# Engines that go on at the last stop, POOL factors for the first retention rows, identity matmuls in the last pairs, gate matching ahead of the first products

## The chip, the core and the metric

One core of a Trainium2 chip runs the whole kernel as one launch. Its engines are TensorE (PE, with PEld for its weight loads), VectorE (DVE), ScalarE (ACT), GpSimd (POOL) and SyncE (SP, which issues transfers). The metric is the device time of one execution in microseconds, the median of several runs.

## The reference

The reference is a decoder of two layers on `x` of shape (2, 1024, 256) in float32, that is 2048 rows of 256. Each layer has three blocks, each with a layer norm ahead of it and its result added to `x`:

```python
x = x + _L0_attn_ref(_layernorm(x), ...)            # softmax attention, 16 heads of 16
x = x + _L0_xattn_ref(_layernorm(x), ctx, ctx, ...) # cross attention to 64 context rows
x = x + _L0_ffn_ref(_layernorm(x), ...)             # 8 experts, top 2, capacity 640, gated
x = x + _L1_attn_ref(_layernorm(x), ...)            # retention with decay, group norm
x = x + _L1_xattn_ref(_layernorm(x), ctx, ctx, ...) # cross attention
x = x + _L1_ffn_ref(_layernorm(x), ...)             # 8 experts, top 2, relu, no capacity
```

The routing of an expert block takes the softmax of the logits, the two best experts of each row and their normalised gates. At layer 0 each expert keeps its 640 heaviest rows.

## The kernel before

The kernel writes out the program of each engine by hand, as one straight order per engine; engines wait for each other at semaphores only. The rows lie in `xr` as 16 tiles of 128, and the cross attention takes them in 8 pairs (`NP`). `of(layer, u)` numbers the pairs over both layers.

`pe_cross` is PE's order for a cross attention. In step `i` it does the scores of pair `i`, turns the probabilities of pair `i - 1` (`turn_probs`, L941), does the logits of pair `i - 3` (L931), weighs the values of pair `i - 1` (L952, L959), multiplies by the output weights (L808) and turns the normed rows of pair `i - 2` (L800). In the last steps (`i == NP` and on) there are no new scores, so that PE follows ACT's exponentials and the DVE's normalising (which starts at L707) step by step. `keep_going(pe, n, bank)` issues n matmuls of the identity with itself (L886), whose result nobody reads; before, 8 and 10 of them stand in step `NP`.

`meet(eng, n)` is a stop for all engines: the engine drains, adds to `barrier` and waits until it stands at `MET[n]`. Stop 4 lies between the cross attention and the experts of layer 1. There DVE, ACT, PE, POOL and SP all wait for 13, the arrival of all five. SP then issues the loads of the biases of layer 1's experts, and `m_w2` counts them and the output weights.

After the stop, `dve_route1` picks the two best experts of each row. PE helps with counts (`pe_count`, L1176, and `pe_before`) and then, in `pe_ids` (L1203), matches slots with row numbers by 32 matmuls, of which the second 16 wait for a second half of a mask (L1143). From its result the DVE makes row numbers (L1149 on), with which POOL fetches rows from memory. `pe_gates` (L1210) matches gates in the same way, once `dve_gates` has made its marks (L1166). At layer 0 the same steps stand in `pe_route0`, and 28 identity matmuls run between `pe_ids` and the turn of the first rows (L1329); at layer 1 it is 18.

`pe_experts1` works through 39 row tiles (`NX`). `body(j, ...)` does the hidden product of tile j + 1 (L1510), the turn of tile j + 2 (L1519, copied by ACT at L1540) and the output product of tile j (L1527). `steps1` calls it twice with parts left out to get going; PE gives it `begun`, which is `pe_gates`, and which stands after both of these calls.

`dve_retention`, `act_retention`, `pool_retention` and `pe_retention` are the retention of layer 1. The rows come back from memory in three parts `BACK` = tiles 0 to 1, 2 to 7 and 8 to 15. For the first part the DVE makes mean and variance (L481) and then, in `factors`, the inverse root by a shift and three Newton steps, and the shift of the norm (`nmr`, L1755). ACT norms the rows with these (L1705), PE turns them (L1597). PE issues 40 identity matmuls ahead of that turn. For the other parts `begin_factors` on the DVE does only the aggregate, and `finish_factors` on POOL does four operations (L766 to L769), among them a power of -0.5. `x_fia` counts these handings over, which is why its later counts shift by one in the change.

Of the kernel before, what the change touches and what calls it, by code (L numbers as in the profile page):

```python
# [11 lines left out]
ALU = mybir.AluOpType  # L12
# [7 lines left out]
NP = NT // 2  # L20
# [47 lines left out]
def decoder(nc, x_in, ctxT, mask0, mask1, w, out):  # L68
    ctx = ExitStack()
    with ctx:  # L70
# [29 lines left out]
        mv = sb("mv", [P, NT, 2])  # L100
        nv = sb("nv", [P, 4, NT])
        nmr = sb("nmr", [P, NT])
# [342 lines left out]
        def meet(eng, n):  # L445

            eng.drain().then_inc(barrier, 1)
            eng.wait_ge(barrier, MET[n])

        def follow(eng, n):  # L450

# [457 lines left out]
        def pe_cross(pe, layer, left=None):  # L909
            def turn_prev(u):  # L910
                pe.wait_ge(x_lo.sem, x_lo.upto(u - 5))
                pe_turn(pe, O_all[:, 2 * u:2 * u + 2, :], x_ta)

            def project_prev(u):
                pe.wait_ge(x_oa.sem, x_oa.upto(u))
                pe.wait_ge(x_ra.sem, x_ra.upto(u - 1))
                if u == 1:
                    pe.wait_ge(h_no.sem, h_no.upto(B * H - 1))
                pe_out_rows(pe, oT1, woA, OWN, x_wa)

            def turn_out(u, U):
                pe.wait_ge(x_xn2.sem, x_xn2.upto(U))
                pe.wait_ge(x_qe.sem, x_qe.upto(of(layer, min(u + 3, NP - 1))))
                pe.wait_ge(x_lo.sem, x_lo.upto(U - 1))
                pe_turn(pe, O_all[:, 2 * u:2 * u + 2, :], x_td)

            def logits(U):
                pe.wait_ge(x_xt2.sem, x_xt2.upto(U))
                for j in range(2):
                    for k in range(KC):  # L930
                        ins = pe.matmul(ps[:, TURN, j * E:j * E + E], xT[:, 1, k, j * P:j * P + P], rw[:, k, :],  # L931
                                        start=(k == 0), stop=(k == KC - 1))
                ins.then_inc(x_lg.sem, 1)

            def turn_probs(U, j):
                pe.wait_ge(x_e.sem, x_e.upto(U, j + 1))
                for r in range(2):
                    pe.wait_ge(x_pe.sem, x_pe.upto(U, 2 * j + r - 1))
                    for g in range(4):
                        h = 8 * r + 2 * g  # L940
                        ins = pe.transpose(ps[:, 2 + r, g * P:g * P + P],  # L941
                                           pr[:, j, h:h + 2, :].rearrange("p e k -> p (e k)"), ident[:])
                    ins.then_inc(x_pt.sem, 1)

            def weigh(u, U):
                pe.wait_ge(x_pe.sem, x_pe.upto(U))
                pe.wait_ge(x_no.sem, x_no.upto(U - 1))
                pe.wait_ge(x_rb.sem, x_rb.upto(U - 1))
                for m in range(KC):
                    for g in range(4):  # L950
                        blk = 4 * (g // 2) + 2 * m + g % 2
                        pe.matmul(ps[32 * g:32 * g + 32, SUM, 0:2 * P],  # L952
                                  ones_bd[:, m, :, :, :].rearrange("p r n e -> p (r n e)"), prT[:, blk, :],
                                  start=(m == 0), stop=(m == KC - 1))
                for m in range(KC):
                    for g in range(4):
                        blk = 4 * (g // 2) + 2 * m + g % 2
                        f = m * P + 32 * g
                        ins = pe.matmul(ps[32 * g:32 * g + 32, OUT, m * 256:m * 256 + 256], Vbd[:, u // 4, f:f + 32],  # L959
                                        prT[:, blk, :], start=True, stop=True)  # L960
                ins.then_inc(x_av.sem, 1)

            for i in range(-2, NP + 3):
                U = of(layer, i)
                if layer == 1 and i == -1:
                    pe.wait_ge(x_cr.sem, x_cr.upto(layer))
                if here(i) and (layer, i) != (0, 0):
                    pe_scores(pe, i, U, 0)
                if here(i - 1):
                    turn_probs(U - 1, 1)  # L970
                if here(i - 3):
                    logits(U - 3)
                if here(i - 1):
                    weigh(i - 1, U - 1)
                if layer == 0 and 0 < i + 2 < NP:
                    turn_prev(i + 2)
                if left and i == 0:
                    left()
                if layer == 1 and 0 < i + 1 < NP:
                    pe_turn_in(pe, layer, i + 1)  # L980
                if here(i):
                    pe_scores(pe, i, U, 1)
                if layer == 0 and 0 < i + 2 < NP:
                    project_prev(i + 2)
                if layer == 0 and 0 < i + 1 < NP:
                    pe_turn_in(pe, layer, i + 1)
                if layer == 1 and here(i + 1):
                    pe_queries(pe, U + 1, TURN)
                if here(i):
                    turn_probs(U, 0)  # L990
                if layer == 0 and 0 < i + 1 < NP:
                    pe_queries(pe, U + 1, TURN)
                if i == NP:
                    keep_going(pe, 8, 0)
                if here(i - 1):
                    pe.wait_ge(x_no.sem, x_no.upto(U - 1))
                    pe_out_rows(pe, oT, xw["o"], OUT, x_wo)
                if here(i - 2):
                    turn_out(i - 2, U - 2)
                if i == NP:  # L1000
                    keep_going(pe, 10, 0)
                if layer == 0 and i == NP + 1:
                    pe_bias(pe)
# [184 lines left out]
        def pe_route0(pe):  # L1188
            for i in range(1, STEPS + 1):
                pe.wait_ge(r_rhs, i)  # L1190
                pe.matmul(ps[:, 0, 0:3 * E], onesb[:], c24b[:].rearrange("p n e -> p (n e)"), start=True, stop=True)\
                  .then_inc(r_sum, 1)
            pe_count(pe, STEPS + 1)
            pe_before(pe, STEPS + 2)
            pe_before(pe, STEPS + 3)
            pe_ids(pe, STEPS + 4, 0)

        def pe_ids(pe, n, layer):
# [285 lines left out]
        def steps1(body, eng, begun=None):  # L1484

            body(-2, 2, False, False, True)
            body(-1, 3, False, True, True)
            if begun:
                begun()
                eng.wait_ge(m_w2, 48)  # L1490
            with eng.Fori(0, NX // 4) as i:
                for s in range(4):
                    body(4 * i + s, s, True, True, True)
            for s in range(3):
                body(NX - 3 + s, s, True, s < 2, s < 1)
# [252 lines left out]
        def dve_retention(v, c):  # L1748
# [1 line left out]
                v.wait_ge(g_back[n], 16)  # L1750
                c(row_stats(v, BACK[n][0], BACK[n][1] - BACK[n][0]))

            def factors(t0, t1):
                norm_factors(v, c, t0, t1)
                v.scalar_tensor_tensor(out=nmr[:, t0:t1], in0=mv[:, t0:t1, 0], scalar=-1.0, in1=nv[:, 0, t0:t1],  # L1755
                                       op0=ALU.mult, op1=ALU.mult).then_inc(e_fa.sem, 1)

            def masked(t, m):
                v.wait_ge(e_s.sem, e_s.upto(t))
                v.wait_ge(e_av.sem, e_av.upto(t - 1))  # L1760
# [60 lines left out]
            v.memset(spaced[:].rearrange("p s j a d -> p (s j a d)"), 0.0).then_inc(e_w, 1)  # L1821
            dve_set_up(v, c, 1)
            rows_back(0)
            factors(*BACK[0])
            rows_back(1)
            v.wait_ge(e_dt, 1)
            for i in range(-1, NT):
# [59 lines left out]
        def pool_retention(pool, c):  # L1887
# [15 lines left out]
            def bias_in(t):  # L1903
                pool.wait_ge(e_ln.sem, e_ln.upto(t))
                pool.tensor_tensor(xr[:, t, :], xr[:, t, :], bias_row, ALU.add).then_inc(e_b.sem, 1)

            pool.wait_ge(e_w, 3)
            for i in range(-1, NT):
                if on(i + 1):
                    rotated(i + 1)  # L1910
                if i == 1:
                    pool.wait_ge(x_fia.sem, x_fia.upto(NP + 1))
                    finish_factors(pool, c, *BACK[2], e_fa)
                if i == 10:
                    pool.wait_ge(x_fia.sem, x_fia.upto(NP + 2))
                    finish_factors(pool, c, 0, TB, x_fa)
                if on(i + 1):
                    queries(i + 1)
# [2 lines left out]
                if on(i + 1):  # L1921
                    bias_in(i + 1)
                if i == -1:
                    pool.wait_ge(x_fia.sem, x_fia.upto(NP))
                    finish_factors(pool, c, *BACK[1], e_fa)
            pool.wait_ge(x_fia.sem, x_fia.upto(NP + 3))
            finish_factors(pool, c, TB, NT, x_fa)

        @block.sync
# [124 lines left out]
        def _(act):  # L2054
# [59 lines left out]
            meet(act, 3)  # L2114
            act_retention(act)
            act_cross(act, c, 1)
            meet(act, 4)
            act.wait_ge(r_sub, 2)
            act.activation(pe_[:], pe_[:], ACT.Exp).then_inc(r_exp, 1)
            act_low(act, 1)  # L2120
# [3 lines left out]
        def _(v):  # L2124
# [112 lines left out]
            meet(v, 3)  # L2237
            scale_last, add_last = dve_retention(v, c)
            dve_cross(v, c, 1, scale_last, add_last)
            meet(v, 4)  # L2240
            dve_route1(v, c)
            dve_experts1(v, c)

# [1 line left out]
        def _(pe):  # L2245
# [149 lines left out]
            pe.wait_ge(x_ld, X_LOADS[1])  # L2395
            pe_context(pe, 1)
            pe_cross(pe, 1, pe_retention(pe))
            meet(pe, 4)
            pe_count(pe, STEPS + 6)
            pe_before(pe, STEPS + 7)  # L2400
            pe_ids(pe, STEPS + 8, 1)
            keep_going(pe, 18, 4)
            pe_experts1(pe)
# [64 lines left out]
```

## Time and profile before

| | us |
|---|---|
| median of the runs | 1695.9 |
| lowest and highest run | 1692.51, 2061.8 |
| profiled execution | 1686.07 |
| its span, first to last instruction | 1684.2 |

| engine | busy us | share of the span |
|---|---|---|
| PE | 1544.4 | 92% |
| PEld | 1101.4 | 65% |
| DVE | 964.7 | 57% |
| ACT | 580.6 | 34% |
| POOL | 398.9 | 24% |

The span divides roughly into attention of layer 0 (to some 490 us), its cross attention (to 596 us), routing (to 660 us) and experts (to 1088 us), the retention (from there to some 1240 us), the cross attention of layer 1 (to 1357 us), its routing (to 1384 us) and its experts. A busy share over the whole span says little about any one of these. The granted clock of PE, a column of the table of windows, is 1.00 at 2.4 GHz and 0.50 at 1.2 GHz; a number between is a mean over both.

### The profile page before, as it was taken

What the parts mean: (1) busy time and instruction counts of PE and PEld (TensorE: products, weight loads), DVE (VectorE), ACT (ScalarE), POOL (GpSimd) and SP (SyncE); (2) the same over time, 40 slices, a digit from 0 to 9 for tenths busy, and PEclk for the clock granted to TensorE, in tenths of its full rate; (3) what the DMA queues carried; (4) which work ended last, traced back from release to release, by engine and by line L of the source; (5) the groups of instructions that cost most, each with busy time, mean ns of one, the idle gap of its engine ahead of it and who ended that gap; (6) DMA issues with size and microseconds to landing.
All of it is one profiled execution on the core that took longest, in us unless ns stands there. A gap on an engine that the chain in (4) does not pass through costs nothing. (4 is left out here: it accounts for less than half of the span.)

```text
span 1684.2 us, 31497 instructions
## 1 busy us (share of the span) xinstructions
PE 1544.4 (92%) x10753; PEld 1101.4 (65%) x10754; DVE 964.7 (57%) x1755; ACT 580.6 (34%) x1133; POOL 398.9 (24%) x545
## 2 busy tenths in 40 slices
PE   6999999999989816999999999999989959999996
PEld 5734343434457615777777777766657649999995
DVE  7678888888779775121111211278889754444443
ACT  3277777777745501111111111033346510000000
POOL 2000000000122103133312111156642113333331
PEclk9999999999999967999999999999999979999998
DMA  2112221111411111134422331110034126666674
GB/s 76 38 44 61 64 60 42 46 43 46 164 33 39 51 45 40 18 97 107 105 60 56 97 91 16 23 44 2 2 97 142 51 101 182 184 187 182 172 180 117
DMA packets 89079, 134.91 MB, mean 80 GB/s; under 512 B 17569, under 2 KB 66081, under 8 KB 88833
## 3 DMA queue, kind: packets, MB, share of 16 engines
q1 hardware_dynamic: 73824, 113.05, 21.4%
q0 software_dynamic: 15168, 20.72, 7.7%
q8 instruction: 54, 0.88, 0.2%
q14 instruction: 33, 0.26, 0.1%
HBM read 98.00 MB, written 20.84 MB: 71 GB/s over the span
## 5 line engine op out<-in xcount | busy, mean ns | idle before, releaser
L2189 DVE TENSOR_REDUCE mx<-ps 128x1 f32<-128x1024 f32 x256 | 300.3, 1215 | 59.0 <-PE ps L2284 59.0
L1347 PE MATMUL ps<-xTe,wide 128*128 128x320 f32 x1024 | 277.4, 433 | 1.6 <-issue 1.1
L1347 PEld LDWEIGHTS ps<-xTe,wide 128*128 128x128 f32 x1024 | 194.3, 190 | 82.1 <-issue 1.3
L1416 DVE TENSOR_TENSOR hTe<-prT,ps 128x320 f32<-128x320 f32 x128 | 62.4, 488 | 213.5 <-ACT prT L1388 206.5
L2087 ACT ACTIVATE wide<-ps 128x512 f32<-128x512 f32 x256 | 139.0, 598 | 65.1 <-PE ps L2293 65.1
L2087 ACT ACTIVATE turns_of_use<-ps 128x512 f32<-128x512 f32 x256 | 139.3, 600 | 59.0 <-PE ps L2293 58.9
L2293 PE MATMUL ps<-QS,KS 99*128 99x512 bf16 x512 | 153.8, 381 | 0.7 <-ACT turns_of_use L2087 0.3
L1510 PEld LDWEIGHTS ps<-xw_all,w1t 128*128 128x128 f32 x1248 | 145.3, 192 | 2.6 <-ACT xw_all L1540 0.7
L1510 PE MATMUL ps<-xw_all,w1t 128*128 128x128 f32 x1248 | 145.8, 275 | 0.5 <-ACT xw_all L1540 0.5
L1388 ACT ACTIVATE prT<-ps 128x320 f32<-128x320 f32 x128 | 55.9, 437 | 261.8 <-PE ps L1347 254.1
L1527 PE MATMUL ps<-wide,hTm 128*128 x624 | 141.0, 379 | 0.0
L1355 PE MATMUL ps<-wide,hTe 128*128 128x256 f32 x640 | 140.6, 379 | 0.0
L2284 PE MATMUL ps<-KS,QS 96*128 96x512 bf16 x512 | 135.1, 379 | 1.3 <-DVE mx L2189 0.5
L1355 PEld LDWEIGHTS ps<-wide,hTe 128*128 128x128 f32 x640 | 121.1, 190 | 17.0
L1222 POOL DMA_INDIRECT sums_of<-pr,put x40 | 62.4, 1559 | 276.7 <-DVE pr L1422 276.7
L1527 PEld LDWEIGHTS ps<-wide,hTm 128*128 128x128 f32 x624 | 115.6, 190 | 14.2
L1540 ACT COPY xw_all<-ps 128x256 f32<-128x256 f32 x39 | 14.5, 372 | 266.6 <-PE ps L1519 266.6
L2293 PEld LDWEIGHTS ps<-QS,KS 99*128 99x128 bf16 x512 | 49.6, 97 | 84.0 <-ACT wide L2087 27.1
L1222 POOL DMA_INDIRECT sums_of<-xw_all,put x39 | 61.8, 1585 | 173.0 <-DVE xw_all L1563 169.9
L2034 POOL TENSOR_TENSOR mpart<-zeros,mx 128x8 bf16<-128x8 f32 x32 | 6.4, 199 | 389.5 <-DVE mx L2189 389.5
L1422 DVE TENSOR_SCALAR pr<-ps,gates 128x256 f32<-128x256 f32 x40 | 19.4, 484 | 123.6 <-PE ps L1355 123.6
L1560 DVE TENSOR_TENSOR xw_all<-ps,b2s 128x256 f32<-128x256 f32 x39 | 16.6, 425 | 120.1 <-PE ps L1527 120.1
(313 smaller groups left out, 2285.8 us busy)
## 6 DMA issues: line engine op xcount, KB each, us to landing
w1t<-in_L_ffn_w SPq DMA_DIRECT2D x39, 1024.0 KB
wide<-in_L_ffn_gate_weight SPq DMA_DIRECT2D x8, 1024.0 KB
wide<-_L_ffn_ff_pre_act_weight SPq DMA_DIRECT2D x8, 1024.0 KB
wide<-L_ffn_ff_post_act_weight SPq DMA_DIRECT2D x8, 1024.0 KB
wide<-in_L_ffn_w SPq DMA_DIRECT2D x1, 8192.0 KB, 27.2
QS<-wide SPq DMA_DIRECT2D x192, 32.0 KB, 2.0
KS<-wide SPq DMA_DIRECT2D x192, 32.0 KB, 2.0
VS<-V_all SPq DMA_DIRECT2D x32, 128.0 KB, 2.1
```

The lines of the kernel that those rows point to most:

```text
L1222: return pool.indirect_dma_start(out=sums_of[layer], out_offset=bass.IndirectOffsetOnAxis(ap=put[:, j:j + 1], axis=0), in_=src, in_offset= ...
L1347: ins = pe.matmul(ps[:, 3 + 2 * (q % 2) + n, 0:HC], wt[:, k, f * P:f * P + P], xTe[:, k, hf * HC:hf * HC + HC], start=(k == 0), stop=(k == ...
L1355: ins = pe.matmul(ps[:, 7 - r % 2, 0:D], hTe[:, g, r * P:r * P + P], post_w(s)[:, g, :], start=(g == 0), stop=(g == F // P - 1))
L1388: act.activation(sgt[:, q % 2, :], ps[:, 3 + 2 * (q % 2), 0:HC], ACT.Silu).then_inc(f_a.sem, 1)
L1416: v.tensor_tensor(hTe[:, f, hf * HC:hf * HC + HC], sgt[:, q % 2, :], ps[:, 4 + 2 * (q % 2), 0:HC], ALU.mult).then_inc(f_m.sem, 1)
L1422: v.tensor_scalar(yrow[:, r, :], ps[:, 7 - r % 2, 0:D], gates[:, bass.ds(5 * e + r, 1)], None, ALU.mult).then_inc(f_ye.sem, 1)
L1510: ins = pe.matmul(ps[:, 1 + 2 * (1 - s) + q, f * P:f * P + P], w1t[:, 1 - s, k, (4 * q + f) * P:(4 * q + f) * P + P], xTm[:, 1 - s, k, :], ...
L1527: ins = pe.matmul(ps[:, 5 + s, 0:D], hTm[:, s, g, :], w2s[:, bass.ds(e, 1), g, :].rearrange("p e d -> p (e d)"), start=(g == 0), stop=(g = ...
L2087: act.activation(PT[q // 8][:, q % 8, :], ps[:, EB[16 * hh + q], :], ACT.Exp).then_inc(h_e.sem, 1)
L2189: v.tensor_reduce(mx[:, s, t:t + 1], ps[:, 2 * (t % 2):2 * (t % 2) + 2, :], AX.XY, ALU.max).then_inc(h_rm.sem, 1)
L2284: ins = pe.matmul(ps[:, 2 * (t % 2) + q, :], QS[0:96, sl, t * P:t * P + P], KS[0:96, sl, q * 512:q * 512 + 512], start=True, stop=True)
L2293: pe.matmul(ps[:, EB[step], :], KS[0:99, sl, q // 2 * P:q // 2 * P + P], QS[0:99, sl, q % 2 * 512:q % 2 * 512 + 512], start=True, stop=True)\
```

## The change

Three engines (DVE, ACT and PE) no longer wait at stop 4: `leave` drains and adds to the barrier without waiting. SP and POOL wait as before. The factors of the first two retention tiles are made by POOL with `finish_factors`, after the DVE's aggregate, and `factors` goes. Identity matmuls are added: 7 ahead of the last pair's second turn of probabilities (after a wait that frees PSUM bank 2), 3 behind the logits of step `NP + 1`, 2 ahead of the last logits (layer 1 alone), 12 ahead of `pe_ids` at both layers and 20 behind `leave`. In `steps1`, `begun` (for PE the matching of gates) and the wait for the output weights stand ahead of the first hidden product.

```diff
+        def leave(eng):
+
+            eng.drain().then_inc(barrier, 1)
+
@@ pe_cross
                 if here(i) and (layer, i) != (0, 0):
                     pe_scores(pe, i, U, 0)
+                if i == NP:
+                    pe.wait_ge(x_pe.sem, x_pe.upto(U - 1, 1))
+                    keep_going(pe, 7, 2)
                 if here(i - 1):
                     turn_probs(U - 1, 1)
+                if layer == 1 and i == NP + 2:
+                    keep_going(pe, 2, 0)
                 if here(i - 3):
                     logits(U - 3)
+                if i == NP + 1:
+                    keep_going(pe, 3, 0)
                 if here(i - 1):
                     weigh(i - 1, U - 1)
@@ pe_route0
             pe_before(pe, STEPS + 3)
+            keep_going(pe, 12, 4)
             pe_ids(pe, STEPS + 4, 0)
@@ steps1
             body(-2, 2, False, False, True)
-            body(-1, 3, False, True, True)
             if begun:
                 begun()
                 eng.wait_ge(m_w2, 48)
+            body(-1, 3, False, True, True)
@@ dve_retention
-            def factors(t0, t1):
-                norm_factors(v, c, t0, t1)
-                v.scalar_tensor_tensor(out=nmr[:, t0:t1], in0=mv[:, t0:t1, 0], scalar=-1.0, in1=nv[:, 0, t0:t1],
-                                       op0=ALU.mult, op1=ALU.mult).then_inc(e_fa.sem, 1)
             rows_back(0)
-            factors(*BACK[0])
+            begin_factors(v, *BACK[0], x_fia)
             rows_back(1)
@@ pool_retention
+            pool.wait_ge(x_fia.sem, x_fia.upto(NP))
+            finish_factors(pool, c, *BACK[0], e_fa)
             pool.wait_ge(e_w, 3)
...
@@ act, then vector
-            meet(act, 4)
+            leave(act)
...
-            meet(v, 4)
+            leave(v)
@@ tensor
-            meet(pe, 4)
+            leave(pe)
+            keep_going(pe, 20, 4)
             pe_count(pe, STEPS + 6)
             pe_before(pe, STEPS + 7)
+            keep_going(pe, 12, 4)
             pe_ids(pe, STEPS + 8, 1)
             keep_going(pe, 18, 4)
             pe_experts1(pe)
```

## Rows read from the trace of the kernel before

**Rows 1.** Chain of waits of the whole span, at layer 1's first products (start us, us, what)
```profile
1383.34 0.45 PE ps L1519 x2
...
1383.81 0.38 ACT xw_all L1540
...
1384.24 3.84 PE ps L1510 x32
...
1388.29 1.68 PE ps L1210 x32
```

**Rows 2.** The drains at the fourth stop by line, and the DVE's first routing operation in the timeline
```profile
L447 POOLq DRAIN  x1: 6465/6465/6465, 1352.5 to 1352.5; - x1
...
L447 DVEq DRAIN  x1: 214/214/214, 1356.7 to 1356.7; - x1
...
1358.95 0.29 DVE L1014 TENSOR_REDUCE tk<-lg 128x16 f32<-128x128 f32 x1 [2.10 <-POOLq L447]
```

**Rows 3.** Windows (us, busy of each engine, PE clock granted, DMA share, GB/s), layer 1's end
```profile
1336.00:1337.00 1.00, 0.00 (x0) 0.00 (x0) 1.00 (x2) 0.42 (x1) 0.00 (x0) 1.00 0.00 0
...
1337.70:1344.40 6.70, 6.70 (x49) 4.49 (x49) 0.65 (x4) 2.62 (x5) 1.28 (x4) 0.53 0.24 80
```

**Rows 4.** Timeline, last pair of layer 1 (start us, us, engine line op, out<-in, [idle<-releaser])
```profile
1337.69 1.65 PE L941 MATMUL ps<-ident,pr 128*128 128x128 f32 x8 [2.31 <-ACT pr L608]
...
1344.49 0.45 DVE L707 STREAM_TRANSPOSE zt<-ps 128x256 f32<-128x256 f32 x1 [3.43 <-PE ps L959]
```

**Rows 5.** Timeline, the same two steps at layer 0
```profile
581.04 1.09 PE L941 MATMUL ps<-ident,pr 128*128 128x128 f32 x8 [2.37 <-ACT pr L608]
...
584.91 0.45 DVE L707 STREAM_TRANSPOSE zt<-ps 128x256 f32<-128x256 f32 x1 [1.78 <-PE ps L959]
```

**Rows 6.** Timeline, the last logits of layer 0 and of layer 1
```profile
595.33 1.03 PE L931 MATMUL ps<-rw,xT 128*128 128x8 f32 x8
...
1354.93 1.71 PE L931 MATMUL ps<-rw,xT 128*128 128x8 f32 x8 [0.68 <-ACT xT L596]
```

**Rows 7.** Timeline, PE's count at layer 1's routing
```profile
1366.26 0.17 PE L1176 MATMUL ps<-c8b,onesb 128*128 128x8 bf16 x1 [9.62 <-DVE tb L1433]
```

**Rows 8.** Timeline, row numbers and first turn of layer 0's experts
```profile
648.14 2.35 DVE L1143 TENSOR_TENSOR O_all<-iota_b,prT 128x2048 bf16<-128x2048 bf16 x2
...
649.41 2.38 PE L1203 MATMUL ps<-O_all 128*128 128x80 bf16 x32 [6.82 <-DVE O_all L1143]
...
651.59 8.31 PE L886 MATMUL ps<-ident 128*128 128x128 f32 x56
...
659.74 0.82 PE L1329 MATMUL ps<-ident,xe 128*128 128x128 f32 x6
...
664.79 1.84 PE L1210 MATMUL ps<-O_all 128*128 128x120 bf16 x32
```

**Rows 9.** Timeline, row numbers and gate marks of layer 1's experts
```profile
1376.58 5.43 PE L886 MATMUL ps<-ident 128*128 128x128 f32 x36
...
1377.24 0.20 DVE L1149 TENSOR_SCALAR row<-ps 128x40 f32<-128x40 f32 x1 [0.42 <-DVE exi L1454]
...
1379.24 4.29 DVE L1166 TENSOR_TENSOR O_all<-xn,gate 128x1280 bf16<-128x1280 bf16 x3
```

**Rows 10.** Timeline, start of the retention
```profile
1090.56 9.09 PE L886 MATMUL ps<-ident 128*128 128x128 f32 x80
...
1095.89 0.25 DVE L481 BATCH_NORM_AGGREGATE mv<-stats 128x2 f32<-128x6 f32 x2
...
1098.88 0.60 ACT L1705 ACTIVATE xn<-xr,nmr,nv 128x256 f32<-128x256 f32 x1 [28.57 <-DVE nmr L1755]
...
1099.54 0.44 PE L1597 MATMUL ps<-ident,xn 128*128 128x128 f32 x2
```

**Rows 11.** Timeline, POOL's factors of the last pair, first operation and who waits
```profile
1350.85 0.19 POOL L766 TENSOR_TENSOR nv<-mv,eps 128x2 f32<-128x2 f32 x1 [10.97 <-DVE mv L682]
...
1352.45 1.09 ACT L569 ACTIVATE O_all<-xr,nmr,nv 128x256 f32<-128x256 f32 x2 [2.48 <-POOL nmr L769]
```

More of the change, by code:

```diff
@@ L1911, in pool_retention @@
                 if i == 1:
-                    pool.wait_ge(x_fia.sem, x_fia.upto(NP + 1))
+                    pool.wait_ge(x_fia.sem, x_fia.upto(NP + 2))
                     finish_factors(pool, c, *BACK[2], e_fa)
                 if i == 10:
-                    pool.wait_ge(x_fia.sem, x_fia.upto(NP + 2))
+                    pool.wait_ge(x_fia.sem, x_fia.upto(NP + 3))
                     finish_factors(pool, c, 0, TB, x_fa)
@@ L1923, in pool_retention @@
                 if i == -1:
-                    pool.wait_ge(x_fia.sem, x_fia.upto(NP))
+                    pool.wait_ge(x_fia.sem, x_fia.upto(NP + 1))
                     finish_factors(pool, c, *BACK[1], e_fa)
-            pool.wait_ge(x_fia.sem, x_fia.upto(NP + 3))
+            pool.wait_ge(x_fia.sem, x_fia.upto(NP + 4))
             finish_factors(pool, c, TB, NT, x_fa)
```

## The prediction

> **What bounds the kernel now.** I read the chain of waits first. From 1384 us to the end it is TensorE (PE) at the experts of layer 1, one product after another at the full clock, and nothing of the change lies there except the order of its first products [rows 1]. So the change can only move the moment at which that stretch begins, and a gain ahead of it counts in full as long as nothing in between is held by something else. Next I read the timelines of the four short stretches that the diff touches, with the granted clock by window. In each of them small steps of PE, DVE, ACT and POOL follow each other and no engine is full: they are chains of latencies, in which PE often stands idle and then works on at half its clock (1.2 instead of 2.4 GHz).
>
> **The three engines at the fourth stop.** The DVE has its last logits, sits idle for 2.10 us and starts routing at 1358.95 us, released by POOL: POOL's drain there runs 6.465 us from 1352.5 us, the DVE's own only 0.214 us [rows 2]. With `leave` the DVE, ACT and PE add to the barrier and go on, so of the 2.10 us only the drain remains: **1.9 us** gained (bounds 1.7, if a little of the semaphore's way stays, and 1.9). The DVE's first operation reads only logits that it wrote itself, and the exponential of ACT waits for the DVE, so neither needs POOL. SP and POOL still meet. What queues behind them is SP's issue of the two bias loads and POOL's first fetch; the fetch waits for slots that come some 20 us later, and the biases are awaited by PE at 1384 us or later [rows 1, 2]. Both stay hidden.
>
> **Identity matmuls in the last pairs.** In layer 1, PE waits 2.31 us for the last probabilities; at 1336 to 1337 us it does nothing, at full clock still, and from 1337.70 to 1344.40 us the granted clock is 0.53 of full: the fall came with the work that followed the idle time [rows 3, 4]. The same step runs in layer 0 after 2.37 us of idling without a fall [rows 5]. That gives the price: from the start of the turned probabilities (L941) to the DVE's next step (L707) it is 1344.49 - 1337.69 = 6.80 us at layer 1, and 584.91 - 581.04 = 3.87 us at layer 0. The change puts 7 identity matmuls into that wait. A call of 40 stands as 80 instructions in 9.09 us [rows 10], two to a matmul and 0.114 us each, so 7 take 14 x 0.114 = 1.6 us and end inside the 2.31 us; they wait for the first copy of the pair's earlier half, which ACT does long before. If they hold the clock, **2.9 us** is gained (bounds 0 and 2.9). The 3 and the 2 further on do the same for the last logits: 8 matmuls in 1.71 us at layer 1 against 1.03 us at layer 0, **0.7 us** (bounds 0 and 0.7) [rows 6]. They cover 0.7 and 0.5 us in front of waits for ACT; with that cover gone they would cost as much. At layer 0 nothing is to be had in this execution, since its clock held.
>
> The 20 after `leave` are 40 instructions: 4.6 us at full clock, 9.1 us at half. PE's next need, the count, came 9.62 us after its last matmul [rows 7], of which the 1.9 us above go, leaving 7.7 us. At full clock they are hidden; wholly at half clock they would hold the count up by 1.4 us. I take 0, as the last logits now run at full clock.
>
> **Identity matmuls ahead of the row numbers.** At layer 0 PE idles 6.82 us ahead of the matching (L1203); 12 more identity matmuls are 24 instructions, 2.7 us at full and 5.5 us at half clock, and hidden either way [rows 8]. The matching then may run at full clock. Its second 16 wait for the DVE's mask, ready at 648.14 + 2.35 = 650.49 us, and end at 649.41 + 2.38 = 651.79 us: 1.3 us. The wider matching of gates took 1.84 us for 32 at full clock, so 0.92 us for 16: **0.4 us** (bounds 0 and 0.4). It passes on to the fetch of rows; the 28 identity matmuls behind are done sooner too and no longer end just at the turn of the rows, as they do at 659.7 us [rows 8]. At layer 1 the DVE ends its own expert table (released by itself, 0.42 us idle ahead of L1149) about when PE ends, so I take 0 of the same 0.4 us [rows 9].
>
> **POOL's power for the first retention rows.** The DVE's thirteen small operations between the aggregate (ends 1095.89 + 0.25 = 1096.14 us) and ACT's normalising (1098.88 us) take 2.7 us. POOL's four took 1352.45 - 1350.85 = 1.6 us elsewhere, with some 0.1 us to hand over [rows 10, 11]. So ACT starts about 1.0 us sooner. But the next step, PE's turn at 1099.54 us, stands behind 80 identity instructions that started at 1090.56 us and run 9.09 us, to 1099.65 us by the model of their ends. With those as cover gone the term would be 1.0 us; with them it is **0.1 us** (bounds 0 and 1.0, nearest to 0, since PE's program order does not change).
>
> This is also where a rule speaks against the change. The Trainium skill, "GPSIMD Engine Reference", section 3.1, says that elementwise work should stay on the DVE, as POOL took 4497 ns where the DVE took 2293 ns. The rows differ, because one power takes the place of eleven of the operations. By the rule, op for op, the term would be a loss, given under the rivals.
>
> **Gates ahead of the first products.** PE first turns row tile 0 (ends 1383.79 us), waits 0.45 us for ACT's copy, multiplies for 3.8 us, turns tile 1, and then matches the gates for 1.68 us [rows 1]. Moved ahead, the matching fills the 0.45 us. But in its old place it covered ACT's copy of tile 1, and that wait of about 0.45 us now stands open. Net **0** (bounds -0.45 and +0.45). The gate marks end at 1379.24 + 4.29 = 1383.53 us, 0.26 us before they are needed [rows 9]; DVE and rows move together, so this margin stays. The wait for the output weights that moves along is long met.
>
> **Sum.** 1.9 + 2.9 + 0.7 + 0.4 + 0.1 + 0 = 6.0 us off. Against the profiled execution's own 1686.07 us (span 1684.2 us) that is 1680.1 us; the timed runs stand higher, with a median of 1695.9 us, and I move that by the same amount: **1689.9 us**.
>
> **Rivals.** *The identity matmuls do not hold the clock.* Then the 2.9, 0.7 and 0.4 us fall away and 2.0 us are left: 1693.9 us. For it: the clock fell with only 2.31 us idle, and 14 instructions leave part of that. Against: layer 0 held with 2.37 us idle [rows 5].
>
> *Layer 0 gains too.* The two layers differ after equal idling, so the fall is not the same every time; where layer 0 loses the clock in the timed runs of before, its 2.9 and 0.7 us come on top: 9.6 us, 1686.3 us.
>
> *Slower: half clock in the first products.* Where the matching runs at full clock, the identity matmuls behind it end sooner. At layer 1, 36 instructions took 5.43 us [rows 9]; at 0.114 us they take 4.1 us, and the idle time until the rows land grows from 1383.34 - 1382.01 = 1.3 us to about 2.7 us, more than the 2.31 us after which the clock fell. At layer 0 the 56 take 6.4 instead of 8.31 us, leaving about 1.9 us. A half-clock stretch like that of [rows 3] (6.70 us at 0.53) loses 6.70 x 0.47 = 3.1 us of work, at both places 6.3 us: slower than before by 0.3 us, 1696.2 us. It decides once such stretches lose more than 6.0 us together.
>
> *POOL is slow at the first factors.* Twice the DVE's 2.7 us instead of 1.6 us would bring ACT 2.7 us later, past the cover: 1689.9 + 0.1 + 2.7 = 1692.7 us. [rows 11] speaks against it. This is what the skill's rule of the section named above would make of it.
>
> **How the numbers follow.** Chances: forecast 0.5, clock not held 0.2, layer 0 too 0.14, half clock in the first products 0.1, slow POOL 0.03, all else 0.03. The likeliest gives 1689.9 us. Two timed runs of before, 1692.51 and 1695.9 us, lie 3.4 us apart; a median can move by that. The range goes from 1686.3 - 3.4 = 1682.9 to 1693.9 + 3.4 = 1697.3 us, rounded out to 1682.5 and 1697.5 us; within it the forecast's own is 1686.5 to 1693.3 us. A measurement of this kernel tells about 2% (34 us) from no change, and every case lies inside that: faster 0.01, same 0.97, slower 0.02, these tails for what I have not seen.
>
> **What would show it.** After: the DVE's first routing operation starts 0.2 to 0.3 us behind its last logits; L941 to L707 takes 3.9 us in both layers and the last logits 1.0 us, at full clock; the retention's first turn still stands right behind identity matmuls; between the first products of layer 1 one wait of about 0.45 us has changed its place. The prediction is wrong if the granted clock falls to half after the fetch of the rows, if the count waits for identity matmuls, or if POOL's four operations end later than the DVE's did.

## The result, and the profile after

The changed kernel takes 1686.31 us (median of 19 runs) against 1693.73 us (19 runs of the kernel before beside it): a ratio of 0.9962, 95% interval 0.9953 to 0.9972, which is 6.4 us less (4.7 to 8.0). The two medians lie 7.4 us apart; the ratio is an estimate of its own over all the runs but one, a run of before at 2061.8 us that lies far outside the others. Forecast were 6.0 us less and 1689.9 us. By the 2% of the measure this is "same".

The profiled executions differ by far less: 1683.6 us of span after, 1684.2 us before. The gain is there, but the profiled execution of after comes 4.2 us late to its first products, in code that the change does not touch:

| start, us | before | after | difference |
|---|---|---|---|
| first products of layer 0 | 14.37 | 18.58 | +4.21 |
| last pair of layer 0 | 581.04 | 585.89 | +4.85 |
| first turn, experts of layer 0 | 659.74 | 664.44 | +4.70 |
| first turn, retention | 1099.54 | 1104.46 | +4.92 |
| last pair of layer 1 | 1337.69 | 1342.72 | +5.03 |
| DVE takes the last logits | 1356.68 | 1358.08 | +1.40 |
| DVE's first routing operation | 1358.95 | 1358.40 | -0.55 |
| POOL's first fetch of rows | 1378.90 | 1377.87 | -1.03 |
| PE turns row tile 0 | 1383.34 | 1382.67 | -0.67 |
| end | 1684.2 | 1683.6 | -0.60 |

So 5.45 us (4.85 + 0.60) were gained between the last pair of layer 0 and the end, and two short stretches hold all of it: 3.63 us in the last pair of layer 1 and its logits, 1.95 us at the stop. Together that is 5.58 us; the rest of the way lost 0.13 us. Timeline of the changed kernel at the last pair of layer 1 (start us, us, engine, line, operation, in brackets the idle time ahead and its releaser):

```profile
1340.25 1.73 PE L890 MATMUL ps<-ident 128*128 128x128 f32 x14
1342.72 1.09 PE L945 MATMUL ps<-ident,pr 128*128 128x128 f32 x8 [0.75 <-ACT pr L612]
...
1346.60 0.45 DVE L711 STREAM_TRANSPOSE zt<-ps 128x256 f32<-128x256 f32 x1 [1.78 <-PE ps L963]
...
1356.99 1.06 PE L935 MATMUL ps<-rw,xT 128*128 128x8 f32 x8 [0.23 <-ACT xT L600]
```

The same stretch by windows (us, busy of PE, PEld, DVE, ACT, POOL, granted clock, DMA share, GB/s):

```profile
1342.70:1346.50 3.80, 3.78 (x49) 2.77 (x49) 0.69 (x4) 2.61 (x5) 1.29 (x4) 1.00 0.01 2
```

These answer to [rows 3, 4, 6]. The seven identity matmuls take 1.73 us and leave 0.75 of the 2.31 us idle; the clock stays at 1.00 where it was 0.53, and L945 to L711 takes 3.88 us instead of 6.80. The last logits take 1.06 us instead of 1.71.

The stop, as in [rows 2], in the drains by line (count, then shortest, median and longest duration in ns, first and last start in us):

```profile
L447 POOLq DRAIN  x1: 6465/6465/6465, 1354.5 to 1354.5; - x1
```

And in the timelines of the DVE and of PE:

```profile
1358.08 0.17 DVE L734 TENSOR_TENSOR lg<-ps,rb 128x16 f32<-128x16 f32 x1 [3.39 <-PE ps L935]
1358.40 0.29 DVE L1025 TENSOR_REDUCE tk<-lg 128x16 f32<-128x128 f32 x1
...
1358.15 4.73 PE L890 MATMUL ps<-ident 128*128 128x128 f32 x40
1365.56 0.18 PE L1187 MATMUL ps<-c8b,onesb 128*128 128x8 bf16 x1 [2.69 <-DVE c8b L1444]
```

POOL's drain is as long as before, and nobody but SP waits for it. Routing starts 0.32 us behind the last logits (before: 2.27 us). The 20 identity matmuls run at full clock and end 2.69 us ahead of the count [rows 7].

Row numbers and first products ([rows 8, 9, 1]), timelines of PE at layer 0, and of DVE and PE at layer 1:

```profile
654.24 2.38 PE L1215 MATMUL ps<-O_all 128*128 128x80 bf16 x32 [2.47 <-DVE O_all L1154]
656.43 6.96 PE L890 MATMUL ps<-ident 128*128 128x128 f32 x56
664.44 0.88 PE L1341 MATMUL ps<-ident,xe 128*128 128x128 f32 x6 [1.06 <-POOLq L1250]
...
1375.95 0.18 DVE L1466 CAST exi<-exf 128x39 int32<-128x39 f32 x1
1376.20 0.20 DVE L1160 TENSOR_SCALAR row<-ps 128x40 f32<-128x40 f32 x1
...
1382.67 0.44 PE L1531 MATMUL ps<-ident,rows 128*128 128x128 f32 x2 [1.70 <-POOLq L1280]
1382.95 1.84 PE L1222 MATMUL ps<-O_all 128*128 128x120 bf16 x32
1384.63 3.79 PE L1522 MATMUL ps<-xw_all,w1t 128*128 128x128 f32 x32
1388.26 0.38 PE L1531 MATMUL ps<-ident,rows 128*128 128x128 f32 x2
1389.35 3.83 PE L1522 MATMUL ps<-xw_all,w1t 128*128 128x128 f32 x32 [0.71 <-ACT xw_all L1552]
```

At layer 0 the twelve identity matmuls end 2.47 us ahead of the matching, the granted clock is 0.50 in it, and it takes 2.38 us as before. At layer 1 the DVE's idle time ahead of L1160 has gone (0.07 us instead of 0.42). The gate marks stand ahead of the first hidden products, and a wait for ACT's copy has moved from ahead of row tile 0 (0.45 us) to ahead of row tile 1 (0.71 us).

The start of the retention ([rows 10]):

```profile
1095.53 9.09 PE L890 MATMUL ps<-ident 128*128 128x128 f32 x80
...
1100.84 0.25 DVE L686 BATCH_NORM_AGGREGATE mv<-stats 128x2 f32<-128x6 f32 x2
...
1102.97 0.60 ACT L1717 ACTIVATE xn<-xr,nmr,nv 128x256 f32<-128x256 f32 x1 [27.69 <-POOL nmr L773]
1104.46 0.38 PE L1609 MATMUL ps<-ident,xn 128*128 128x128 f32 x2
```

ACT starts 1.88 us behind the aggregate instead of 2.74, but PE's turn stands 8.93 us behind the start of the identity matmuls, as before (8.98).

### The profile page after: what moved, and what is told of

Its sections match the earlier page's. It is cut to its first block and busy times, and to the rows that moved or that the text cites. A ratio compares the mean times of both kernels' runs of the same rounds, so it can differ in the third digit from the quotient of the medians.

```text
span 1683.6 us, 31752 instructions
## 1 busy us (share of the span) xinstructions
PE 1555.7 (92%) x10885; PEld 1113.3 (66%) x10886; DVE 966.4 (57%) x1742; ACT 580.6 (34%) x1133; POOL 400.3 (24%) x549
```

## The experiments

The theory: the stop and the last pairs of both layers make the gain, the stop because POOL's drain held routing up, the pairs because PE lost half its clock there in many executions; the other parts bring next to nothing. The rivals: the drain can be avoided in another way; the pairs bring little in the median, since the clock falls only now and then; the POOL factors or the gates carry part of it.

### The parts alone

`e1_leave`, the kernel before with only the stop changed:

```diff
+        def leave(eng):
+            eng.drain().then_inc(barrier, 1)
-            meet(act, 4)
+            leave(act)
...
-            meet(v, 4)
+            leave(v)
...
-            meet(pe, 4)
+            leave(pe)
```

> The kernel before with one part of the change: DVE, ACT and PE go on at stop 4 (no identity matmuls with it). My theory: the last logits of layer 1 to the DVE's first routing operation falls from 2.27 us (1356.68 to 1358.95 us) to about 0.3 us, and PE's count moves up by as much; the time falls by 1.9 us, ratio 0.9989. Rival: the wait only moves on, as POOL or SP come late for the row fetch or the biases; then the 1.9 us come back before the first turn of rows and the ratio is 1.000.

Measured: 0.9971 (0.9955 to 0.9987), 4.9 us less with an interval of 2.2 to 7.6 us. Routing starts 0.31 us behind the last logits. The step is as forecast; the time is more than the step. In this profiled execution PE lost the clock in the last pair of layer 0 and held it in layer 1, the other way round than in [rows 4, 5].

`e2_pairs`, with only the identity matmuls of the last pairs:

```diff
+                if i == NP:
+                    pe.wait_ge(x_pe.sem, x_pe.upto(U - 1, 1))
+                    keep_going(pe, 7, 2)
...
+                if layer == 1 and i == NP + 2:
+                    keep_going(pe, 2, 0)
...
+                if i == NP + 1:
+                    keep_going(pe, 3, 0)
```

> The kernel before with the identity matmuls of the last pairs alone (7, 3 and 2). My theory: the clock stays at full in the last pair of both layers; from the second turn of probabilities to the DVE's normalising it takes 3.9 us in both (before 6.80 us at layer 1 in its profile) and the last logits 1.0 us; the time falls by 3.6 us where only layer 1 had lost the clock and by up to 7.2 us where both had, ratio 0.9957 to 0.9979. Rival: the identity matmuls do not hold the clock; then the granted clock is half there as before, and the ratio is 1.000.

Measured: 0.9966 (0.9951 to 0.9981), 5.8 us less. The pairs take 3.88 us in both layers and the last logits 1.03 and 1.06 us. What follows the last logits in the DVE's timeline shows that their part is not passed on while the stop stands:

```profile
1359.69 0.17 DVE L730 TENSOR_TENSOR lg<-ps,rb 128x16 f32<-128x16 f32 x1 [3.44 <-PE ps L931]
1362.61 0.29 DVE L1021 TENSOR_REDUCE tk<-lg 128x16 f32<-128x128 f32 x1 [2.75 <-POOLq L447]
```

The logits come 0.65 us sooner than in [rows 6], and the DVE waits 2.75 us for POOL instead of 2.10.

`e3_gates`, with only the order of the gates changed, and `e4_pool`, with only POOL's factors:

```diff
-            body(-1, 3, False, True, True)
             if begun:
                 begun()
                 eng.wait_ge(m_w2, 48)
+            body(-1, 3, False, True, True)
```

```diff
-            factors(*BACK[0])
+            begin_factors(v, *BACK[0], x_fia)
...
+            pool.wait_ge(x_fia.sem, x_fia.upto(NP))
+            finish_factors(pool, c, *BACK[0], e_fa)
```

> The kernel before with the matching of gates ahead of the first products alone. My theory: the wait for ACT's copy of the first row tile (0.45 us) closes, and one for the copy of the second tile opens, 0.45 to 0.7 us ahead of the second hidden product; time the same, ratio 1.000 within its interval. Rival: the order saves the first wait without opening another, 0.45 us off, which only the profile can tell.

> The kernel before with POOL's factors for the first retention rows alone. My theory: ACT norms the first tile about 1.0 us sooner against the aggregate, but PE's turn of it still follows the 80 identity instructions; from the first of these to the turn 8.9 to 9.0 us as before (8.98 us), ratio 1.000. Rival, slow POOL: ACT starts later than the 2.7 us behind the aggregate that it needs with the DVE's factors, and the turn moves back by up to 2.7 us, ratio up to 1.0016.

Measured: 0.9999 (0.9988 to 1.0009) and 1.0007 (0.9994 to 1.0021). Neither shows any of the gain; by the intervals it is at most 2.0 us and 1.0 us. In `e3_gates` the wait ahead of the first hidden products is gone and one of 0.71 us stands ahead of the second. With POOL's factors ACT starts 1.87 us behind the aggregate, and the turn stays 8.93 us behind the start of the identity matmuls.

### The stop and its drain

`e10_stop` is the changed kernel with the stop back; `e11_drain` is the kernel before with one line more:

```diff
-            leave(act)
+            meet(act, 4)
...
-            leave(v)
+            meet(v, 4)
...
-            leave(pe)
+            meet(pe, 4)
```

```diff
             pool_experts0(pool)
+            pool.drain()
             follow(pool, 3)
```

> The changed kernel with the fourth stop as it was: ACT, DVE and PE wait there again for POOL's drain; all identity matmuls stay. Theory: POOL's drain is of fixed length (6.47 us from its last factors), so the last logits' earlier end cannot be used: from the last logits to the first routing operation 2.6 to 2.9 us again instead of 0.32 us, and the kernel 2.6 us slower than the changed one, about 0.9977 of the kernel before. Rival: the stop cost only what the drains show where the clock is full, and the 20 identity matmuls behind it make up for the rest: within 1 us of the changed kernel, 0.996.

> The kernel before with one more drain of POOL, put in ahead of its wait for the third stop. Theory A: the 6.47 us are what POOL's drain pays once for its indirect transfers of layer 0, so they are spent early, POOL's drain at the fourth stop is as short as the other engines' (under 0.3 us), the DVE's 2.10 us of idling there are gone and the kernel gains 1.9 us (ratio 0.9989), as leaving the stop does. Theory B: the drain at the fourth stop takes 6.47 us whatever went before on POOL, since it belongs to the factors that POOL computes just ahead of it: no gain, ratio 1.0000, and the idling stays above 2 us.

Measured: `e10_stop` 0.9977 (0.9963 to 0.9990), 0.0015 or 2.5 us above the changed kernel (-0.3 to 5.3 us, from the two half-widths put together); from the last logits to routing 2.93 us. `e11_drain` 0.9989 (0.9977 to 1.0001), 1.9 us less (-0.2 to 3.9). Both intervals hold zero: that the stop costs these microseconds is shown by the traces, and the times only agree with it. The drains of `e11_drain` by line, and behind them the DVE's timeline:

```profile
L2047 POOLq DRAIN  x1: 6465/6465/6465, 1097.0 to 1097.0; - x1
...
L447 POOLq DRAIN  x1: 40/40/40, 1354.5 to 1354.5; - x1
```

```profile
1359.33 0.17 DVE L730 TENSOR_TENSOR lg<-ps,rb 128x16 f32<-128x16 f32 x1 [4.96 <-PE ps L931]
1359.64 0.29 DVE L1014 TENSOR_REDUCE tk<-lg 128x16 f32<-128x128 f32 x1
```

Theory A holds in every figure of the trace: the 6465 ns are paid once, behind the indirect transfers of layer 0, hidden at 1097 us; the drain at the stop takes 40 ns although the same factors stand ahead of it, and routing starts 0.31 us behind the logits with the stop as it was. One drain at a place with nothing to hold up does the same for this step as leaving the stop. That the indirect transfers cause it, and not some other work of POOL in layer 0's experts, was not separated further; the drain of the second stop, which has none of them ahead, took 41 ns.

### The pairs, over many executions

`e9_no_pairs` is the changed kernel without the 7, 3 and 2 (the diff of `e2_pairs` the other way round).

> The changed kernel without the 7, 3 and 2 identity matmuls in the last pairs. Theory: in an execution in which PE loses the clock in the last pair of layer 1, L945 to L711 takes 6.8 us again and the last logits 1.7 us, 3.6 us more than the changed kernel's; where layer 0 loses it too, 3.6 us more again. Timed: between 1.5 and 7 us slower than the changed kernel, ratio to the kernel before 0.997 to 1.000. Rival: the clock is lost there only now and then, and the pairs bring under 1 us in the median: ratio 0.9965.

Measured: 1.0004 (0.9991 to 1.0017), 0.0042 or 7.1 us above the changed kernel. Windows within its two last pairs, layer 0 and layer 1:

```profile
586.20:593.10 6.90, 6.90 (x49) 4.69 (x49) 0.62 (x4) 2.54 (x5) 1.29 (x4) 0.51 0.22 76
1347.60:1353.50 5.90, 5.90 (x45) 3.69 (x44) 0.17 (x1) 2.27 (x4) 1.29 (x4) 0.50 0.28 93
```

Half clock in both. Each kernel has one profiled execution. With all of them side by side, those without these identity matmuls differ at these places, though their code there is the same, and those with them do not (us from the start of the last turned probabilities to the DVE's transpose, and of the last logits):

| | pair, layer 0 | logits, layer 0 | pair, layer 1 | logits, layer 1 |
|---|---|---|---|---|
| before | 3.87 | 1.03 | 6.80 | 1.71 |
| `e1_leave` | 7.10 | 1.72 | 3.87 | 1.87 |
| `e3_gates` | 5.29 | 1.03 | 6.92 | 1.88 |
| `e4_pool` | 6.76 | 1.03 | 6.67 | 1.45 |
| `e5_pool_short` | 6.93 | 1.72 | 6.59 | 1.27 |
| `e6_short` | 3.87 | 1.71 | 7.05 | 1.88 |
| `e9_no_pairs` | 7.01 | 1.72 | 6.64 | 1.38 |
| `e11_drain` | 3.88 | 1.03 | 3.87 | 1.87 |
| mean of these eight | 5.59 | 1.37 | 6.05 | 1.66 |
| the six with them (each) | 3.87 to 3.88 | 1.03 | 3.87 to 3.88 | 1.06 |

The differences of the means are 1.71, 0.34, 2.17 and 0.60 us, 4.8 us together. The steps between lose too when the clock is down (in `e6_short` 0.96 us between the transpose and the last logits of layer 0): over the whole way from the last turned probabilities, to the start of routing at layer 0 and to the DVE's last logits at layer 1, the means are 18.00 against 15.69 and 18.28 against 15.37 us, 5.2 us together. So the pairs are worth 4.8 to 5.2 us on average by the traces; 5.8 us (`e2_pairs`) and 7.1 us (`e9_no_pairs`) are what the timed runs give, both with intervals that hold this (3.2 to 8.3 us, and, from the two half-widths of 0.0010 and 0.0013 put together, 4.4 to 9.8 us).

### What covers POOL's factors

`e6_short` is the kernel before with fewer identity matmuls ahead of the retention, `e5_pool_short` the same with POOL's factors:

```diff
-            keep_going(pe, 20, TURN)
+            keep_going(pe, 8, TURN)
             for i in range(-2, NT):
```

> The kernel before with POOL's factors for the first retention rows, and with the second 20 of the 40 identity matmuls ahead of the retention cut to 8. Theory: these identity matmuls cover what POOL gains; with 24 fewer instructions (2.7 us) PE is free before ACT's normed rows come, the turn follows ACT, and stands about 1.0 us earlier behind the aggregate's end than in the same cut without POOL's factors: aggregate's end to ACT's normalising 1.88 us, to the turn 2.5 us. Rival: something else holds the turn (the drain of the stop, the query projection), and it stays 3.3 us behind the aggregate.

> The kernel before with the same cut of the identity matmuls (28 instead of 40 in all) and nothing else. Theory: the turn stood behind both the identity matmuls and ACT's normed rows, which end within 0.1 us of each other, so the cut alone gains nothing: aggregate's end to ACT 2.74 us, to the turn 3.4 us. Rival: the identity matmuls alone held the turn, and it comes up to 1 us sooner. If the clock falls in the wait that the cut opens, the first products of the retention run slower, in both kernels alike.

Measured: from the aggregate's end to the turn 2.53 us (1105.13 to 1107.66) with POOL's factors and 3.39 us (1102.48 to 1105.87) without; the cover was what held the 0.86 us back. But the cut itself costs: `e6_short` 1.0023 (1.0008 to 1.0039), `e5_pool_short` 1.0002 (0.9984 to 1.0021). PE's timelines, `e5_pool_short` first:

```profile
1107.66 0.44 PE L1597 MATMUL ps<-ident,xn 128*128 128x128 f32 x2 [1.78 <-ACT xn L1705]
1108.56 1.98 PE L1604 MATMUL ps<-wide,xT 128*128 128x512 f32 x4 [0.46 <-ACT xT L1710]
```

```profile
1105.87 0.44 PE L1597 MATMUL ps<-ident,xn 128*128 128x128 f32 x2 [2.68 <-ACT xn L1705]
1106.77 3.05 PE L1604 MATMUL ps<-wide,xT 128*128 128x512 f32 x4 [0.46 <-ACT xT L1710]
```

In `e6_short` the products behind 2.68 us of idling run at half clock (3.05 us), in `e5_pool_short` those behind 1.78 us at full clock (1.98 us). That is 1.1 us of the 3.9 us by which `e6_short` is slower; the rest was not found. Shortening the cover lost time, and POOL's factors on top of it brought the kernel back only to about where it had been.

### Attempts to go on

`e7_turn1` turns row tile 1 ahead of the first hidden products; `e8_ids` has 22 instead of 12 identity matmuls ahead of the matching of row numbers; `e12_more` has the first of these, and 16 ahead of the matching, 32 instead of 28 and 24 instead of 18 ahead of the rows:

```diff
-            body(-1, 3, False, True, True)
+            body(-1, 3, False, False, True)
+            body(-1, 3, False, True, False)
```

```diff
-            keep_going(pe, 12, 4)
+            keep_going(pe, 22, 4)
             pe_ids(pe, STEPS + 4, 0)
...
-            keep_going(pe, 12, 4)
+            keep_going(pe, 22, 4)
             pe_ids(pe, STEPS + 8, 1)
```

> The changed kernel with PE's turn of row tile 1 put ahead of the first hidden products of row tile 0. Theory: the turn and ACT's copy of tile 1 are then covered by the 3.79 us of hidden products, the 0.71 us of waiting ahead of the hidden products of tile 1 falls away, and the kernel gains 0.5 to 0.7 us over the changed one (ratio to the kernel before 0.9958). Rival: row tile 1 or its copy is late there, PE waits ahead of the hidden products of tile 0 instead, and nothing is gained (0.9962) or up to 1 us lost.

> The changed kernel with 22 instead of 12 identity matmuls ahead of the matching of row numbers, in both layers. Theory: the 12 end 2.5 us ahead of the matching at layer 0 and the clock falls again (0.50 granted, 2.38 us for 32 matmuls); 22 end about 0.2 us ahead of it, the clock holds, the second 16 take 0.9 instead of 1.3 us and the row numbers come 0.4 us sooner at layer 0, 0 to 0.3 us sooner at layer 1. Timed: 0.9958 to 0.9962. Rival: the identity matmuls run at half clock, end behind the DVE's mask and hold the matching up by 1 us or more.

> The changed kernel with the turn of row tile 1 ahead of the first hidden products, and with more identity matmuls in the idle stretches that are left: 16 instead of 12 ahead of the matching in both layers, 32 instead of 28 ahead of the first rows of layer 0, 24 instead of 18 ahead of those of layer 1. Theory: the first products lose the clock in some executions after the 1 to 3 us in which PE waits for the rows; shorter waits make this rarer. Against the changed kernel 0.5 to 0.7 us from the turn and up to 1.3 us from the clock: ratio to the kernel before 0.995 to 0.996, 32 matmuls of hidden products in 3.8 us and the matching of row numbers in 1.9 us. Rival: the added identity matmuls run at half clock in part and end behind the rows, and the sum is no better than with the turn alone, 0.9955 or more.

Measured: 0.9955 (0.9939 to 0.9971), 0.9973 (0.9963 to 0.9984) and 0.9965 (0.9952 to 0.9977); none can be told from the changed kernel's 0.9962. In `e7_turn1` the wait for ACT's copy is gone and another stands in its place, in PE's timeline:

```profile
1383.46 3.74 PE L1523 MATMUL ps<-xw_all,w1t 128*128 128x128 f32 x32
1387.60 3.83 PE L1523 MATMUL ps<-xw_all,w1t 128*128 128x128 f32 x32 [0.40 <-DMA w1t<-in_L_ffn_w]
```

The second load of weights, issued only when row tile 0 has landed, is late next; 0.36 us are gained from the turn of tile 0 to the third hidden products (13.66 us instead of 14.02). In `e12_more` that load comes 0.81 us late and the gain is gone, though no clock was lost there. In `e8_ids` the matching of layer 0 takes 1.89 us instead of 2.38: the forecast 0.4 us is there to be had. From the start of the DVE's mask to the row numbers it is then 3.40 us instead of 3.77. It is had in four of the six profiled executions with identity matmuls ahead of it (1.88 or 1.89 us; `e7_turn1` and `e10_stop` with the twelve of the change), not in the two others (2.38), and in none of the eight without.

## Why the prediction was right, and where not

**The stop: right.** 1.9 us forecast, 1.95 us in the profile; the timed 2.5 us, when the stop is put back into the changed kernel, and 1.9 us in `e11_drain` agree, both with intervals that hold zero. The timed gain of `e1_leave` alone (2.2 to 7.6 us) lies above it, and `e9_no_pairs`, which has the same step and the four smaller edits but no identity matmuls in the pairs, lies above the kernel before rather than below it. The three kernels in which routing follows the logits at once and the pairs are missing average 0.9988, or 2.0 us less, about the step's 1.9. Why two of them differ from each other by more than their intervals stays open. The profiled executions differ by as much at other places, by 4.2 us at the start of the kernel (last section) and by up to 3.2 us in each last pair, and how often that fell out one way or the other in the timed runs is not known.

**The last pairs: the mechanism right, the split over the layers wrong.** The step that failed is the zero for layer 0. "At layer 0 nothing is to be had in this execution, since its clock held" made one execution the case. The clock fell in the last pair of layer 0 in five of eight executions and in that of layer 1 in six of eight. With the logits the term is 2.8 us at layer 1 and 2.05 at layer 0 instead of 3.6 and 0, so the rival "layer 0 gains too" was half true: not its whole price in each execution, but a share of it in the mean. The Trainium skill, "TensorE: Matmul & The Clock Gate", Part 1, says of the start of a kernel that one and the same kernel shows different stretches at the low clock from run to run; these traces show the like in the middle of one, in kernels with the same code at that place.

**The last logits: right in size, with a condition that the sum does not name.** 0.65 us in the profile, but they count only together with `leave`: with the stop in place POOL's drain takes them back (2.75 instead of 2.10 us, `e2_pairs`).

**Row numbers at layer 0: missed in this execution.** The clock was at half again in the matching, 2.47 us behind the twelve, and nothing of the 0.4 us came; with the same twelve it came in `e7_turn1` and `e10_stop`, so that the term is a matter of chance too. The identity matmuls behind them (28 at 656.43 us) did run faster, and the turn stands behind the rows now, as forecast. Layer 1: nothing was forecast and 0.1 us came in the end. The row numbers were 0.49 us sooner behind the start of routing, but from POOL's fetch to the turn it then took 4.80 us instead of 4.44. The turn stands 5.3 to 5.5 us behind the issue of the first load of weights in all fourteen profiled executions; this pairing of rows and weights was seen, not tried.

**POOL's factors: right.** ACT starts 0.9 us sooner and nothing comes of it; `e5_pool_short` shows the cover. From the aggregate to ACT it is 1.88 us with POOL's four operations and 2.74 us with the DVE's thirteen. The rule of the Trainium skill, "GPSIMD Engine Reference", section 3.1, that elementwise work stays on the DVE speaks of one operation against the same one; here the measurement decides for POOL.

**Gates: right.** A wait of 0.45 us became one of 0.71 us elsewhere; 0.2 us lost in the profile, 0.9999 timed.

**The slower rival** (half clock in the first products) did not come in the changed kernel's profile, where the clock stayed at 1.00 after 1.70 us of idling. At layer 1 it came in four of the other profiled executions, at 5.46 or 5.47 us instead of 3.8 for 32 matmuls: 1.7 us, not 3.1. In two (`e2_pairs`, `e6_short`) these were the first hidden products behind the rows, in two (`e5_pool_short`, `e9_no_pairs`) the second, behind other waits of 2.67 and 1.98 us. PE's timeline in `e2_pairs`:

```profile
1387.90 5.47 PE L1517 MATMUL ps<-xw_all,w1t 128*128 128x128 f32 x32 [0.46 <-ACT xw_all L1547]
```

Three of those four have no identity matmuls ahead of the matching, so it comes without that part of the change as well. At layer 0 it came once, in `e8_ids` after 1.93 us of idling (8 products in 2.94 us instead of 2.39). At layer 1 the same execution kept its clock after 2.96 us. So the idle time alone, on which the rival went, does not tell.

**The sum.** By the means of the traces it is 1.9 + 4.8 = 6.7 us (7.1 with the steps between), and 0.2 us each for the row numbers (won, in the mean over the six executions that have these matmuls) and the gates (lost): 6.4 us is measured, with an interval of 4.7 to 8.0. That 6.0 us was forecast owes something to luck: 1.2 us too little for the pairs and 0.4 us too much for the row numbers in this execution cancel in part. The level, 1689.9 against 1686.31 us, is 3.6 us off, of which 2.2 us because three runs of before had a median of 1695.9 us and nineteen have 1693.73. That puts the measured level just below the band that the forecast gave itself (1686.5 to 1693.3 us) and on the 1686.3 us of the rival "layer 0 gains too". This is chance: that rival had 9.6 us less, and 6.4 us less was measured.

## What to carry to other kernels

A fall of the clock that one profile shows can be a matter of chance (here 11 of 16 last pairs, with the same code): price it over the places where it can happen, not where one execution had it, and compare several profiled executions before putting zero for the others. A drain can be long for work that was done hundreds of us ago; look which drain is the first behind that work, and pay it where nobody waits. A gain on a step that runs beside a longer one ahead of a stop is worth nothing until the stop is gone, so such edits are priced together: in `e2_pairs` the 0.65 us of the last logits, which run beside POOL's drain, were lost, and the 2.9 us of the pair, which lies ahead of that drain, were not.

## What was not expected of the hardware

**POOL's drain.** 6465 ns in each of the fourteen profiled executions, at whichever drain came first behind layer 0's experts, and 40 or 41 ns at the other. A wait for transfers still in flight does not fit: at 1354.5 us the indirect transfers of layer 0 had been issued over 250 us earlier, and the drain was as long as in `e11_drain`, 4 us behind the issue of the last of them.

**4.2 us at the start.** Timelines of DVE and POOL, the kernel before and then the changed one:

```profile
11.76 0.35 DVE L2146 TENSOR_SCALAR turns_of_use<-turns_of_use,qsm 128x256 f32<-128x256 f32 x1
11.87 0.70 POOL L2023 MEMSET V_all<- 128x256 f32 x1 [7.28 <-issue]
```

```profile
11.87 0.54 POOL L2032 MEMSET V_all<- 128x256 f32 x1 [7.27 <-issue]
11.94 4.43 DVE L2155 TENSOR_SCALAR turns_of_use<-turns_of_use,qsm 128x256 f32<-128x256 f32 x1
12.25 3.97 POOL L2034 MEMSET V_all<- 128x240 f32 x16
```

The same DVE operation takes 0.35 us where it starts at 11.76 or 11.77 us (before, `e1_leave`, `e4_pool`) and 4.33 to 4.58 us, to the end of POOL's seventeen memsets, where it starts at 11.79 us or later (the other eleven). Its start follows the landing of x: the DVE's first aggregate of x stands at 6.17 or 6.18 us in the three and at 6.21 us or later in the eleven. The first products come at 14.37 or 14.38 us in the one case and at 18.56 to 18.59 us in the other. The Trainium skill, "SBUF — State Buffer", section "SBUF: two separate sides", says that VectorE, in some kinds of its operations, and GpSimd share a pair of ports, which one of them holds for a whole instruction while the other is blocked. The eleven executions fit that, except that seventeen memsets and not one hold the DVE; that the ports are the cause is not shown. Moving the memsets was not tried; by these rows 4.2 us lie there, nearly as much as the pairs.

**An idle time that went with other code.** The DVE waits 0.42 or 0.43 us for its own expert table ahead of the row numbers of layer 1 in the six profiled executions whose DVE program computes the first retention factors itself, and under 0.1 us in the eight where POOL does, whatever PE's clock. Why was not found.
